# Mixture of experts by sorted rows for three of four images in a vision tower on 8 cores

### What is the reference?

```python
def _moe(x, router_w, w_in, b_in, w_out, b_out):     # 32 images x 256 tokens, D = H = 256, E = 8, K = 2
    x2 = x.reshape(T, Dm)
    probs = jax.nn.softmax(x2 @ router_w, axis=-1)
    top_p, top_e = jax.lax.top_k(probs, K)
    flat_e, flat_p = top_e.reshape(-1), top_p.reshape(-1)
    tok = jnp.repeat(jnp.arange(T), K)
    order = jnp.argsort(flat_e)
    se, sp, st = (flat_e[order], flat_p[order], tok[order])
    xd = x2[st]
    for e in range(E):
        m = (se == e)[:, None]
        h = h + jnp.where(m, jax.nn.gelu(xd @ w_in[e] + b_in[e]), 0.0)
    for e in range(E):
        m = (se == e)[:, None]
        y = y + jnp.where(m, h @ w_out[e] + b_out[e], 0.0)
    y = y * sp[:, None]
    out = jnp.zeros((T, Dm), x.dtype).at[st].add(y)

h = h + _L1_attn_ref(_layernorm(h), ...)
h = h + _L1_ffn_ref(_layernorm(h), ...)              # _moe
```

### What does the change do?

Image 0 stays dense. Of images 1 to 3 each token's two (token, expert) pairs become rows. Every image gets its lead-in at the start of `back`, between the first five dense experts of image 0. VectorE ranks the logits, TensorE counts with a triangular matrix how many earlier rows each expert has, and each pair so gets a row number; GpSimd scatters the normed tokens into a DRAM buffer by indirect DMA (12 transfers of 128 rows), in regions of 1536 rows per expert. 19 tiles of 128 rows are then gathered back (19 transfers), each tile being of one expert, whose number TensorE loads into a register that addresses the weights. Each tile is transposed, multiplied up with the rows as the stationary operand, transposed again, passed through GELU, multiplied down and stored to a second DRAM buffer, from which GpSimd gathers each token's two outputs (12 transfers), and VectorE adds them with their gates. The last three dense experts of image 0 follow the tiles. Rows of tiles that hold no token must be finite, so the buffer (6 MB) is cleared during the delta rule: 2 MB from a zero tile, then twice 2 MB from DRAM to DRAM. The norm weight is multiplied into `wo` once on GpSimd, in place of four ScalarE passes over the attention outputs. Some dozen semaphores are taken and cleared in the stage before. The diff, cut to its core:

```diff
+TOP = 2
+CLEARED = 16
...
+    def clear_rows(self, eng, zeros):
+        eng.dma_start(self.rows_x[0:P * CLEARED, :].rearrange("(p r) c -> p (r c)", p=P), zeros).then_inc(self.s_blank, 16)
+    def copy_cleared(self, eng):
+        each = P * CLEARED
+        for first in range(each, self.rows_x.shape[0], each):
+            eng.dma_start(self.rows_x[first:first + each, :], self.rows_x[0:each, :]).then_inc(self.s_blank, 16)
...
+def slots_of(NB):
+    return (TOP * (NB - 1) * T - E) // P + E
...
+        wo = self.tiles["wo"].rearrange("p c n -> p (c n)")
+        self.nc.gpsimd.tensor_scalar(wo, wo, self.tiles["nw"][:, 0:1], None, mybir.AluOpType.mult
+                                     ).then_inc(self.s_ow, 1)
...
+            sp.wait_ge(s_eye, 5)
+            loads.clear_rows(sp, inv[0][:, :, :].rearrange("p m t -> p (m t)"))
             for n in range(NB):
                 store(n)
+                if n == 0:
+                    sp.wait_ge(loads.s_blank, 16)
                 place(n)
+                if n == 1:
+                    loads.copy_cleared(sp)
...
+    EARLY = 5
+    J = (NB - 1) * NT
+    ROWS = J * P
+    SLOTS = slots_of(NB)
+    rows_x = loads.rows_x
+    rows_y = nc.dram_tensor("scr_rows_of_slots", (SLOTS * P, C), f32, kind="Internal").ap()
...
+            for i in range(SLOTS):
+                sp.wait_ge(s_syo, i + 1)
+                sp.dma_start(rows_y[i * P:(i + 1) * P, :], ys[i][:, :]).then_inc(s_sys, 16)
...
+            def scatter(n):
+                pool.wait_ge(s_rows, n)
+                if n == 1:
+                    pool.wait_ge(loads.s_blank, loads.blank_done)
+                for t in range(NT):
+                    for k in range(TOP):
+                        nc.gpsimd.indirect_dma_start(
+                            out=rows_x[:, :], out_offset=bass.IndirectOffsetOnAxis(row_of[:, n, k, t:t + 1], 0),
+                            in_=xn[n][:, t, :], in_offset=None).then_inc(s_scat, 16)
+            def gather(i):
+                nc.gpsimd.indirect_dma_start(
+                    out=xg[i][:, :], out_offset=None, in_=rows_x[:, :],
+                    in_offset=bass.IndirectOffsetOnAxis(src_of[:, i:i + 1], 0)).then_inc(s_xg[i], 16)
+            def gather_y(n):
+                for t in range(NT):
+                    for k in range(TOP):
+                        nc.gpsimd.indirect_dma_start(
+                            out=yg[n - 1][k][t][:, :], out_offset=None, in_=rows_y[:, :],
+                            in_offset=bass.IndirectOffsetOnAxis(y_of[:, k, n - 1, t:t + 1], 0)).then_inc(s_yg[n - 1], 16)
+            numbers()
+            lead.rnorm(pool, 1)
+            pool.wait_ge(s_base, 5)
+            exponentials(0)
+            lead.rnorm(pool, 2)
+            lead.rnorm(pool, 3)
+            scatter(1)
+            exponentials(1)
+            scatter(2)
+            scatter(3)
+            exponentials(2)
+            pool.wait_ge(s_scat, 16 * TOP * J)
+            pool.wait_ge(s_src, 1)
+            for i in range(SLOTS):
+                gather(i)
+                if i == 3:
+                    exponentials(3)
+            pool.wait_ge(s_sys, 16 * SLOTS)
+            pool.wait_ge(s_yrow, 1)
+            for n in range(1, NB):
+                gather_y(n)
...
+            def rows(n):
+                dve.wait_ge(s_cum, n)
+                cum = pB[:, (n - 1) * NT * E:n * NT * E].rearrange("p (a e) -> p a e", a=NT)
+                then(TT(place[:, :, :], cum, region[:, :].unsqueeze(1).to_broadcast([P, NT, E]), ALU.add), s_row)
+                for k in range(TOP):
+                    last = STT(place_k[:, k, :, :], rank[:, n, :, :], float(k), place[:, :, :], ALU.is_equal, ALU.mult)
+                then(last, s_row)
+                then(RED(row_f[:, n, :, :], place_k[:, :, :, :], AX.X, ALU.add), s_row)
+                TS(row_of[:, n, :, :], row_f[:, n, :, :], -1.0, None, ALU.add).then_inc(s_rows, 1)
...
+                then(TT(base_t[:, :, :], mine[:, :, :], each(base_e), ALU.mult), s_slot)
+                then(RED(base[:, :], base_t[:, :, :], AX.X, ALU.add), s_slot)
+                TT(src_of[:, :], base[:, :], lane[:, :], ALU.add).then_inc(s_src, 1)
...
+            def x_out(i):
+                dve.wait_ge(s_sx, i + 1)
+                if i >= 2:
+                    dve.wait_ge(s_su, i - 1)
+                CP(xs[i % 2][:, :, :].rearrange("p c t -> p (c t)"), pX[:, 0:C]).then_inc(s_sxo, 1)
+            def h_out(i):
+                dve.wait_ge(s_su, i + 1)
+                if i >= 2:
+                    dve.wait_ge(s_st, i - 1)
+                CP(hs[i % 2][:, :], pA[:, 0:C]).then_inc(s_suo, 1)
+            def combine(n):
+                dve.wait_ge(s_yg[n - 1], 16 * TOP * NT)
+                for k in range(TOP):
                     for t in range(NT):
-                        mine = prob[:, t, :].unsqueeze(2).to_broadcast([P, E, E])
-                        theirs = prob[:, t, :].unsqueeze(1).to_broadcast([P, E, E])
-                        TT(gt[:, t, :, :], theirs, mine, ALU.is_gt)
-                        last = TT(eq[:, t, :, :], theirs, mine, ALU.is_equal)
-                    link(last)
-                    for t in range(NT):
-                        last = TT(eq[:, t, :, :], eq[:, t, :, :], first[:, :, :], ALU.mult)
-                    link(last)
-                    flat = lambda a: a[:, :, :, :].rearrange("p a e f -> p (a e f)")
-                    TT(flat(gt), flat(gt), flat(eq), ALU.add).then_inc(s_gate, 1)
-                    dve.wait_ge(s_gate, at(n, 1, 3))
-                    RED(rank[:, :, :].rearrange("p a e -> p (a e)"), gt[:, :, :, :].rearrange("p a e f -> p (a e) f"),
-                        AX.X, ALU.add).then_inc(s_gate, 1)
-                    dve.wait_ge(s_gate, at(n, 2, 3))
-                    nc.vector.scalar_tensor_tensor(gate[next_][:, :, :], rank[:, :, :], 2.0, prob[:, :, :], ALU.is_lt,
-                                                   ALU.mult).then_inc(s_gate, 1)
-                def add(e):
-                    if e == 0:
-                        dve.wait_ge(s_gate, at(b, 3, 3))
-                        dve.wait_ge(s_st, at(b, 0, unit=16, **CREDIT))
-                    dve.wait_ge(s_yp, at(b, e + 1, E, credit=AHEAD))
-                    if e:
-                        dve.wait_ge(s_acc, at(b, e, E, credit=AHEAD))
-                    for t in range(NT):
-                        last = nc.vector.scalar_tensor_tensor(acc[:, t, :], pY[e % 2][:, t, :],
-                                                              gate[parity][:, t, e:e + 1],
-                                                              (acc if e else h3[parity])[:, t, :], ALU.mult, ALU.add)
-                    last.then_inc(s_acc, 1)
-                for e in range(E):
-                    if experts:
-                        add(e)
-                    if prepare and n >= 1 and e == 0:
-                        lead.residual(dve, n, pA)
-                    if prepare and n >= 1 and e == 1:
-                        lead.normed(dve, n)
-                    if prepare and e == 3:
-                        less_max()
-                    if prepare and e == 4:
-                        gates()
-                if experts:
-                    dve.wait_ge(s_acc, at(b, E, E, credit=AHEAD))
-                    dve.wait_ge(s_bp, at(b, 1))
-                    TT(acc[:, :, :].rearrange("p a c -> p (a c)"), acc[:, :, :].rearrange("p a c -> p (a c)"), pB[:, :],
-                       ALU.add).then_inc(s_out, 1)
-                assert m[0] == (PER if prepare else 0)
-            rounds(dve, body)
+                        last = STT(acc[n][:, t, :], yg[n - 1][k][t][:, :], gate_k[:, n, k, t:t + 1], acc[n][:, t, :],
+                                   ALU.mult, ALU.add)
+                    if k == 0:
+                        last.then_inc(s_comb, 1)
+                        dve.wait_ge(s_comb, n)
+                last.then_inc(s_out, 1)
...
+            for i in range(SLOTS):
+                if i + 2 < SLOTS:
+                    x_out(i + 2)
+                h_out(i)
+                if i == 1:
+                    y_rows()
+                if 2 <= i < 1 + NB:
+                    gates(i - 1)
+                if 9 <= i < 9 + NB:
+                    add_bias(i - 9)
+            for e in range(EARLY, E):
+                add(e)
+            for n in range(1, NB):
+                combine(n)
...
+            def h_hidden(i):
+                if i == 0:
+                    sc.wait_ge(s_bias, 1)
+                sc.wait_ge(s_st, i + 1)
+                if i >= 2:
+                    sc.wait_ge(s_sy, i - 1)
+                for c in range(CT):
+                    last = A(hT[i % 2][:, c, :], pB[:, c * P:(c + 1) * P], ACT.Gelu_apprx_tanh,
+                             bias=bias[:, c, i:i + 1])
+                last.then_inc(s_sto, 1)
+            def y_out(i):
+                sc.wait_ge(s_sy, i + 1)
```

(168 more changed lines are left out.)

471 lines of the change are left out of this document (294 added, 177 removed).

### What does the profiler show before the change?

One profiled execution on the slowest core, in us unless ns is written; L12 is line 12 of the kernel. 1 busy time (PEld: TensorE's weight loads), 2 busy tenths in 40 slices (PEclk: granted clock), 3 DMA queues, 4 the chain that ended last, 5 costly groups with the idle time before them and its releaser, 6 DMA issues. The chain is left out here.

```text
span 620.2 us, 9071 instructions; the slowest of 8 cores (613.7 to 620.2 us)
## 1 busy us (share of the span) xinstructions
PE 521.8 (84%) x3640; PEld 387.3 (62%) x3640; DVE 347.7 (56%) x774; ACT 204.6 (33%) x350; POOL 170.8 (28%) x196
## 2 busy tenths in 40 slices
PE   9999978899987797868565578578876999999997
PEld 7775655656655565646441134266765788888885
DVE  6244676764887377477998558525364234343422
ACT  0025215222513431136564877300013222222221
POOL 0200100316126210515279899700000120110100
PEclk9998999999999976987777898779999689999999
DMA  5501001000000000001234250150800000000000
GB/s 165 149 1 52 1 1 53 1 18 2 2 1 18 0 2 0 18 1 51 35 102 88 54 103 1 50 121 4 270 0 2 18 18 17 18 15 4 1 17 18
DMA packets 52443, 23.10 MB, mean 37 GB/s; under 512 B 38943, under 2 KB 50737, under 8 KB 52401
## 3 DMA queue, kind: packets, MB, share of 16 engines
q1 hardware_dynamic: 52180, 22.46, 14.0%
q10 hardware_dynamic: 221, 0.06, 0.0%
HBM read 16.22 MB, written 6.29 MB: 36 GB/s over the span
## 5 line engine op out<-in xcount | busy, mean ns | idle before, releaser
L2251 PE MATMUL m_pH<-lanes_then_lead_in,head_then_expert_weights 128*128 128x256 f32 x256 | 64.0, 396 | 0.0
L2260 PE MATMUL m_pY<-head_then_expert_weights,m_hid 128*128 128x256 f32 x256 | 61.5, 385 | 0.0
L54 POOL TENSOR_TENSOR idle_pool<-idle_pool 1x1 f32<-1x1 f32 x14 | 4.8, 343 | 205.8 <-DVE ln_mv L784 204.2
L2155 DVE SCALAR_TENSOR_TENSOR m_acc<-m_pY,m_gate,m_acc 128x256 f32<-128x256 f32 x56 | 24.5, 479 | 62.2 <-PE m_pY L2260 62.2
L2196 ACT ACTIVATE m_hid<-m_pH,m_bi 128x256 f32<-128x256 f32 x64 | 26.9, 470 | 84.8 <-PE m_pH L2251 84.8
L2251 PEld LDWEIGHTS m_pH<-lanes_then_lead_in,head_then_expert_weights 128*128 128x128 f32 x256 | 49.6, 198 | 8.0 <-issue 1.3
L2260 PEld LDWEIGHTS m_pY<-head_then_expert_weights,m_hid 128*128 128x128 f32 x256 | 49.2, 193 | 6.9
L818 DVE TENSOR_TENSOR att<-p_ab,causal 128x768 f32<-128x768 f32 x32 | 30.4, 951 | 31.0 <-PE p_ab L1200 31.0
L1589 POOL TENSOR_TENSOR d_qk_causal<-d_qk_causal,causal 128x512 f32<-128x512 f32 x32 | 39.4, 1280 | 0.0
L1200 PE MATMUL p_ab<-feats 64*128 64x256 f32 (+1 forms) x256 | 31.7, 369 | 6.7 <-DVE att L818 6.7
L1200 PEld LDWEIGHTS p_ab<-feats 64*128 64x128 f32 x256 | 23.5, 198 | 18.7 <-DVE att L818 9.0
(11 more groups left out here) (280 smaller groups left out, 1059.4 us busy)
## 6 DMA issues: line engine op xcount, KB each, us to landing
head_then_expert_weights<-in_w_in SPq DMA_DIRECT2D x1, 2048.0 KB, 12.5
head_then_expert_weights<-in_w_dn SPq DMA_DIRECT2D x1, 2048.0 KB, 18.0
xin<-in_x SPq DMA_DIRECT2D x12, 132.0 KB
xin<-in_x SPq DMA_DIRECT2D x24, 65.0 KB
scr_lanes_k<-d_kk_of_chunks SPq DMA_DIRECT2D x3, 512.0 KB, 2.7
scr_h<-h SPq DMA_DIRECT2D x4, 256.0 KB, 2.1
lanes_then_lead_in<-scr_lanes_k SPq DMA_DIRECT2D x8, 128.0 KB, 3.7
d_squares<-scr_lanes_k SPq DMA_DIRECT2D x8, 128.0 KB, 3.6
```

Source lines behind the costliest of these rows:

```text
L2155: last = nc.vector.scalar_tensor_tensor(acc[:, t, :], pY[e % 2][:, t, :], gate[parity][:, t, e:e + 1], (acc if e else h3[parity])[:, t, :] ...
L2251: last = mm(pH[e % 2][:, f, :], wi[:, e, c, f * P:(f + 1) * P], xT[parity][:, c, :], start=(c == 0), stop=(c == CT - 1))
L2260: last = mm(pY[e % 2][:, t, :], hid[:, e % 2, c, t * P:(t + 1) * P], wd[:, e, c, :], start=(c == 0), stop=(c == CT - 1))
```

### What were the times without the change?

| | |
|---|---|
| median of 3 runs (range) | 621.35 us (621.33 to 621.91) |
| profiled execution, slowest core | span 620.2 us |
| busy: PE / PEld / DVE / ACT / POOL | 84% / 62% / 56% / 33% / 28% |

### Did it help?

The edit cost 1.7% of the run time.

The changed kernel took 631.36 us (629.71 to 632.65, 4 runs) beside 621.34 us (620.99 to 621.91) before: ratio 1.0167, 95% interval 1.0145 to 1.019. It is slower by 1.7%, where 602 us was forecast. In some executions of either kernel the cores of one die show a lower granted clock throughout and the time is longer; the ratios leave those out.

A forecast was written before the change was run, and what follows sets the result against it. TensorE's work and new waits were taken to bound the expert stage: dense work until about 514 us, standing to 523, tiles to near 574, a 26 us tail to 600, with start and finish 602 us, range 586 to 622.

The forecast's parts named there:

- What bounds the expert stage: Expert stage, 483 us to 617.7 us: waits almost only on TensorE, VectorE and ScalarE mostly idle; three dense images hold 83 us.
- The tile loop: Routed tiles of images 1 to 3: 19 at 2.4 us, 46 us in all, ending near 574 us with gates and biases.
- the tail: After the last tile: stores landing, twelve gathers at 16 us, combination and store; 26 us, covering three dense experts, end 600.
- gates and biases: Extra TensorE work in the tile loop, beyond 46 us of tiles; with it the loop ends near 574 us.
- The wait before the tiles: TensorE stands about 9 us, from about 514 to 523 us, for third image's ranks, scatters and a 2.9 us GpSimd power.
- The price of an indirect transfer: GpSimd's output gathers: half of a plain 256 KB load's 2.7 us landing per issue, 16 us for twelve.
- The clearing copies: Clearing by 4 MB of copies after the second placement, about 367 us: costs 0 to 5 us, mostly 0.
- The strongest way to the other side: Indirect transfers at 2.7 us each and tile rounds of 3.4 us by evictions add some 40 us: 640 us; slower 0.16.

### Why was the prediction wrong?

The forecast was 602 us, from 83 us of dense expert matmuls for three images that become 19 tiles at 2.4 us, less 9 us of waiting before the tiles and a tail. The kernel took 631.4 us, where it had taken 621.3. The main cause of the slowdown is a stop in the tile loop: TensorE, VectorE and ScalarE of the four cores of one die stand for 4 to 10 us, while GpSimd's indirect gathers of the tiles run beside it. These four cores end at 627.4 us (their median), against 619.1 before; the other four end at 614.5 us, as before (614.7). When plain loads replaced those gathers (one run, 623.17 us) no core stopped in the loop, and of the six cores that were granted the full clock there the slowest ended at 619.8 us. The rest of the expected gain, which would have made even that die faster, went into a loop longer than reckoned and a later first tile.

- **What bounds the expert stage.** It was said that only TensorE's work and new waits count. TensorE's work did fall (22 us of busy time), but after the change it no longer sets the end. With the three dense experts that stood behind the tiles, 10.4 us of TensorE work, moved ahead of them, the kernel took 631.24 us: no difference. The path now is GpSimd's chain, the tile loop, and GpSimd's chain again.
- **The tile loop: 51 us forecast, 62.0 to 63.0 us on one die, 72.5 to 74.9 us on the other.** This is the step that failed: 2.4 us for each tile and nothing that holds the loop up. It is 24 of the 30 us by which the profiled execution missed (632.3 against 602); the later first tile is 9, and the tail gave 3 back. Its parts:
  - 10 to 12 us are the stop and what follows it (72.5 to 74.9 us against 62.0 to 63.0), on one die only. With plain loads of the same size in place of the 19 indirect gathers no core stopped in the loop, and neither did one when TensorE waited until all gathers had landed; each was run once. With the register loads taken out it stayed. With two of GpSimd's powers moved in among the gathers it began 23 to 25 us after the first tile instead of 17 to 18, so it is not bound to a place in TensorE's code. On all 20 cores that had it, in five kernels, the last late start fell 3.1 to 6.8 us after the last tile gather was issued. The forecast knew no such thing.
  - The start and the end of the loop. With all dense experts moved ahead, 14.7 us passed on core 0 from the first tile to the start of the fourth round (526.50 to 541.23 us), where the forecast has 7.2, and 4.8 us at the end, after the last tile's matmuls up; the loop was as long as in the change, 62.8 us. In the first rounds the transposes wait for a tile or for a copy, and the clock is granted at 1.2 GHz for most of them. It fell although TensorE had been busy at 2.4 GHz up to 1.6 us before the first tile, and the loop was hardly shorter (62.0 us and more) when all tiles had landed beforehand, behind 33 us and more of standing. So neither the wait before the loop nor the coming of the tiles one by one is needed for the slow start. That it is the filling of the pipeline alone is not shown, as no run took both away together.
  - 2.67 us is the steady round against 2.4. (The rounds with bias matmuls take 3.4 to 3.6 us; 5 us were forecast for gates and biases.) The four 256-column matmuls and four transposes take the forecast 2.2 us. The register load, with the addressing by register, is all of the rest: with weights at fixed addresses this round took 2.17 us, and the loop was 7.0 us shorter (55.2 to 55.9 us), 0.37 us for each tile on average and 0.50 in a plain round. The Trainium skill, "DMA: Bandwidth & Descriptors", section "Latency and other measured facts", gives a floor of about 600 ns for a `tensor_load`. Whether that is the instruction that fills the register here no run shows; what the runs show on the path is less, 0.50 us at most.
- **The wait before the tiles: 9 us forecast to 523 us, first tile at 532.3 us on the slowest core.** That GpSimd's chain would set the first tile was right; its length was not, and neither was the end of the work ahead of it. TensorE did stand 8.0 us there, but from 524.3 us and not from 514: the five dense experts, lead-ins and logits had kept it busy for 36.1 of the 39 us from 485. That the wait itself came out near 9 us is luck. Twelve scatters at some 1.25 us and two powers at 2.93 us keep GpSimd busy almost without a gap for the 21 us from the first scatter to the first tile gather. Only one power had been counted, and the scatters had no price. With both powers moved in among the gathers this stretch took 17.7 us, 3.6 us less, and the kernel took some 3.5 us less.
- **The price of an indirect transfer.** Half of 2.7 us, the landing of a plain load, was taken for each issue, 1.35 us; it is 1.22 to 1.25 us. That half a landing came so near to an issue is luck, as no row had shown one. The tail, 23.3 us from the last tile, came out below the 26 us reckoned. With all dense experts ahead of the tiles and twelve plain loads in place of the output gathers the tail was 15.3 us and the kernel 621.15 us. The Trainium skill, "DMA: Bandwidth & Descriptors", section "SWDGE vs HWDGE vs iDMA", says how the two kinds differ: GpSimd computes an indirect transfer's descriptors in software, while those that SyncE issues have them from hardware. The traces agree so far as the price goes: 0.95 us and 0.27 to 0.3 us of issue for the one, 0.32 to 0.43 us for the other.
- **The clearing copies: 0 to 5 us, mostly 0.** Right as far as the traces show, though the two copies of 2 MB, in flight together, landed in 22.3 us and not 18 on the slowest core. With 2 MB written and 4 MB copied, the expert stage starts 1.8 to 3 us earlier than before on cores 4 and 7 and 1.4 to 1.6 us later on cores 0 and 3. It was not tried alone. (The regions of the buffer hold 768 rows per expert, not the 1536 given with the change: 6144 rows of 1 KB make its 6 MB.)
- **The strongest way to the other side** was 640 us, from dear transfers and a loop bound by its evictions. An indirect transfer took 1.25 us of issue and not 2.7, and with weights at fixed addresses, the evictions as they were, a round took 2.17 us and not 3.4. So it had the sign for the wrong reason.

The change would not have reached 602 us without the stop either: with no stop in any loop, the plain tile loads gave 623.17 us, and 610.9 to 619.8 us on the six cores of full clock. What stays open is how the gathers hold up the compute engines, and why it is one die at a time (cores 0 to 3 in the run of the change, 4 to 7 in the four other kernels that had it). The traces show that VectorE and ScalarE stand for up to 14.7 us in one wait though the matmuls that they wait for have ended, and one thing more: on the die with the stop, records are missing. Cores 0 to 3 of the change have 2,238 to 2,312 records of landings, cores 4 to 7 have 2,772 to 2,774, and the missing ones fall in the stretches in which indirect transfers run. In all six kernels edited from the change it is cores 4 to 7 that lack them, also in the two without the stop in the loop; and there, beside the output gathers, VectorE still began its last addition up to 10.3 us late. So on one die something is amiss while indirect transfers run, also where it costs the kernel nothing. Whether the recording of the trace itself has a part in it is not shown by any run here.

### What carries over to other kernels?

Work saved on the busiest engine counts only as far as that engine stays the path: here routing turned a stage bound by TensorE into one bound by scatter, gather, tile chain and gather in series, and 10 us of TensorE's work then moved about for nothing. Price every indirect transfer of 128 rows at GpSimd's 1.25 us of issue in series, and the powers between them, before counting what the smaller matmuls save; where a plain load can do it, it took a third of that. Compare the dies as well as the engines: the metric is the slowest core, and here one die was unchanged and the other 8 us later.

### What did the hardware show that was not expected?

Indirect gathers beside a loop of short matmuls stopped TensorE, VectorE and ScalarE on the four cores of one die for 4 to 10 us, in the profiled execution of the change and in those of the four edited kernels that kept the gathers there (in some of them in two or three pieces); without the gathers beside the loop it was in neither of two runs, though VectorE's last addition, beside the output gathers, still came 1.6 to 10.3 us late on cores of one die. On that die records of landings are missing where indirect transfers run, in all seven traces of the changed kernel and its edits (2,174 to 2,535 of some 2,774 are there); the other die lacks 30 at most. The granted clock fell to half at the start of the loop even 1.6 us after a stretch of 15 us in which TensorE had been busy for 14.3 us at full clock.
